# Scattering edge records from 812 columns without index checks, in a four-layer graph network kernel

**Profile.** One profiled execution on the slowest core, in us unless ns is written; L12 is line 12 of the kernel. 1 busy time (PEld: TensorE's weight loads), 2 busy tenths in 40 slices (PEclk: granted clock), 3 DMA queues, 4 the chain that ended last, 5 costly groups with the idle time before them and its releaser, 6 DMA issues. The chain is left out here.

```text
span 6993.8 us, 108716 instructions
## 1 busy us (share of the span) xinstructions
PE 3427.8 (49%) x33505; PEld 2686.3 (38%) x33640; DVE 3226.7 (46%) x6523; ACT 1340.9 (19%) x3067; POOL 4547.2 (65%) x4437
## 2 busy tenths in 40 slices
PE   0222222599999767754444444233333344444376
PEld 0222221355555466643344333222222333333365
DVE  6100000477777788885666666232344422222244
ACT  0000000122222145533444332000000122222100
POOL 4677777677777445537777772777777477777600
PEclk9999999555555555555555556666656677777788
DMA  5222221344444434423322323222211222222265
GB/s 100 83 81 80 84 79 56 115 129 131 129 125 132 111 123 138 138 78 75 76 74 74 74 74 92 61 52 52 51 48 48 51 74 76 73 74 77 74 161 138
DMA packets 343925, 622.99 MB, mean 89 GB/s; under 512 B 78949, under 2 KB 234503, under 8 KB 323760
## 3 DMA queue, kind: packets, MB, share of 16 engines
q1 hardware_dynamic: 198076, 331.89, 15.0%
q0 software_dynamic: 135616, 233.91, 14.6%
q10 hardware_dynamic: 10164, 56.28, 2.0%
HBM read 398.59 MB, written 225.12 MB: 89 GB/s over the span
## 5 line engine op out<-in xcount | busy, mean ns | idle before, releaser
L462 POOL DMA_INDIRECT ring<-node_rows,idx_ring x1664 | 1693.7, 1018 | 624.7 <-issue 521.5
L462 POOL DMA_INDIRECT ring<-rel_rows,idx_ring x832 | 818.2, 983 | 382.4 <-issue 381.2
L488 POOL DMA_INDIRECT messages<-ring,idx_ring x832 | 826.3, 993 | 326.7 <-issue 325.7
L1570 PE MATMUL PS<-ring,ohf 128*128 128x128 f32 x3328 | 598.9, 346 | 877.0 <-DMA ring<-rel_rows,idx_ring 699.7
L445 POOL DMA_INDIRECT records<-ring,idx_ring x832 | 809.3, 973 | 303.1 <-issue 262.6
L1570 PEld LDWEIGHTS PS<-ring,ohf 128*128 128x128 f32 x3328 | 538.6, 250 | 937.7 <-issue 931.0
L686 DVE TENSOR_REDUCE hbuf<-PS 128x1024 f32 (+1 forms) x416 | 505.4, 1223 | 167.2 <-PE PS L1449 138.3
L1362 PE MATMUL PS<-wea,scaled 128*128 128x8 f32 x832 | 186.0, 362 | 774.0 <-DVE ring L618 774.0
L838 DVE TENSOR_SCALAR ohf<-iota,rec 128x128 f32<-128x128 f32 x832 | 237.2, 366 | 709.9 <-PE PS L1570 700.8
L1449 PE MATMUL PS<-apartT,ohT 48*128 48x128 bf16 x3328 | 503.9, 305 | 55.3 <-issue 54.4
L1362 PEld LDWEIGHTS PS<-wea,scaled 128*128 128x128 f32 x832 | 181.3, 330 | 794.2 <-issue 731.7
(11 more groups left out here) (258 smaller groups left out, 7010.2 us busy)
## 6 DMA issues: line engine op xcount, KB each, us to landing
arena<-hotT_rows SPq DMA_DIRECT2D x156, 512.0 KB, 3.7
edge_rows<-ring SPq DMA_DIRECT2D x52, 1056.0 KB
ring<-edge_rows SPq DMA_DIRECT2D x52, 1056.0 KB, 4.9
messages<-att ACTq DMA_DIRECT2D x52, 1032.0 KB, 8.9
ring<-messages SPq DMA_DIRECT2D x52, 1032.0 KB, 5.7
ring<-node_rows,idx_ring POOLq DMA_INDIRECT x1664
hotT_rows<-arena SPq DMA_DIRECT2D x52, 512.0 KB, 3.0
arena<-in_edge_attr_dram SPq DMA_DIRECT2D x52, 492.0 KB
```

Source lines behind the costliest of these rows:

```text
L462: pool.indirect_dma_start(out=ring[:, h, t, 0:w], out_offset=None, in_=table, in_offset=bass.IndirectOffsetOnAxis(ap=idx_ring[:, h, t:t + ...
L488: pool.indirect_dma_start(out=messages[:, :], out_offset=bass.IndirectOffsetOnAxis(ap=idx_ring[:, h, t:t + 1], axis=0), in_=ring[:, h, t, ...
L1570: last = pe.matmul(PS[:, bass.ds(blocks[t] * D, D)], ohf[:, q % 2, t, :], ring[:, h, q * GT + t, 0:D], start=False, stop=True, skip_group_ ...
```

**Starting point.**

| | before |
|---|---|
| time, median of 3 runs | 7005.23 us (7004.22 to 7005.53) |
| span of the profiled execution, first to last instruction | 6993.8 us |
| mean granted TensorE clock, share of full speed | 0.671 |
| GpSimd busy | 4547.2 us (65%) |
| TensorE matmul busy | 3427.8 us (49%) |
| VectorE busy | 3226.7 us (46%) |
| records scatters, GpSimd busy | 809.3 us in 832, from 195.5 to 1266.5 us |
| messages scatters, GpSimd busy | 826.3 us in 832, from 5526.6 to 6616.2 us |

**Task.**

```python
edge_index = stack([src, dst])
x = layernorm(x + L0(x, edge_index, edge_attr_64, W_node, W_edge, a))   # attention per edge, softmax per target, weighted sum
x = layernorm(x + L1(x, edge_index, W_proj, att_src, att_tgt, bias))    # the same kind, without edge features
x = layernorm(x + L2(x, src, dst, edge_type_8, edge_weight1, W, b))     # relu(segment_sum((x @ W[type] + b[type])[src] * weight, dst))
x = layernorm(x + L3(x, edge_index, edge_type_24, weight))              # segment_sum(x[dst] * weight[type24], src)
```

**Patch.** The records loop works on 29 rounds of 2 x 14 columns, 812 columns in all, where it had 26 rounds of 2 x 16. With 812 edges on each partition, 127 partitions are full and the last one holds a single edge. The indirect scatters of both loops lose their bounds check. Both tables get twice as many rows; a padding slot's row number is now its own slot's number behind the part that is read. So the array of positions starts from a scan (one value for each slot) instead of a constant. The layers still work on 832 columns of records read back, and the messages loop still has 832 scatters.

```diff
+    RH = 14
+    RR = -(-E // (P * 2 * RH))
+    T0 = 2 * RH * RR
-    EFULL = E // T
-    EREST = E - EFULL * T
+    EFULL = E // T0
+    EREST = E - EFULL * T0
+    RHEAD = max(1, -(-EREST // (2 * RH)))
...
-    POS_PAD = float(P * 8192 + P - 1)
...
-        records = nc.dram_tensor("records", (ROWS, FW), fp32, kind=KIND).ap()
+        records = nc.dram_tensor("records", (2 * ROWS, FW), fp32, kind=KIND).ap()
-        messages = nc.dram_tensor("messages", (ROWS, MW), fp32, kind=KIND).ap()
+        messages = nc.dram_tensor("messages", (2 * ROWS, MW), fp32, kind=KIND).ap()
...
+        def pairs(q):
+
+            return min(4, RH // 2 - 4 * q)
...
-            last_row = pool.to_reg(ROWS - 1)
             def scatter_records(i, first):
                 for h in range(2):
                     hold(pool, "rec_staged", 2 * i + h + 1)
-                    for t in range(HALF):
+                    for t in range(RH):
                         pool.indirect_dma_start(
                             out=records[:, :], out_offset=bass.IndirectOffsetOnAxis(ap=idx_ring[:, h, t:t + 1], axis=0),
-                            in_=rec_ring(h)[:, t, :], in_offset=None,
-                            bounds_check=last_row, oob_is_err=False).then_inc(sem(f"rec_scattered{h}"), 16)
-
-            loop(pool, RINGS, scatter_records)
+                            in_=rec_ring(h)[:, t, :], in_offset=None).then_inc(sem(f"rec_scattered{h}"), 16)
+
+            loop(pool, RR, scatter_records)
...
                         pool.indirect_dma_start(
                             out=messages[:, :], out_offset=bass.IndirectOffsetOnAxis(ap=idx_ring[:, h, t:t + 1], axis=0),
-                            in_=ring[:, h, t, 0:MW], in_offset=None,
-                            bounds_check=last_row, oob_is_err=False).then_inc(sem(f"msg_scattered{h}"), 16)
+                            in_=ring[:, h, t, 0:MW], in_offset=None).then_inc(sem(f"msg_scattered{h}"), 16)
...
-            nc.vector.memset(posf, POS_PAD)
+            nc.vector.memset(pad_step, float(P))
+            nc.vector.tensor_scalar(pad_pos, tval[:, 0:1], float(T * P), float(T * P - 1), ALU.mult, ALU.add)
+            dve.drain()
+            nc.vector.tensor_tensor_scan(posf, zrow, pad_step.to_broadcast([P, T]), pad_pos, ALU.add, ALU.add)
...
                     for q in range(2):
...
-                        for j in range(4):
+                        for j in range(pairs(q)):
                             c = (4 * q + j) * 2 * KE
                             last = pe.transpose(bank(q, j * P, j * P + P), attr[:, h, c:c + 2 * KE], ident[:, :])
...
```

More of the change, by code:

```diff
@@ L72, in gnn_resnorm_kernel @@
     TG = TPAD // P
-    EFULL = E // T
-    EREST = E - EFULL * T
+    RH = 14
[4 more added lines that the diff above has]
+    RHEAD = max(1, -(-EREST // (2 * RH)))
+    assert T0 <= T and RHEAD < RR and RR > RINGS and RH % 2 == 0
     FW = 16
@@ L86, in gnn_resnorm_kernel @@
     XI = NB // XB
-    assert NB % XB == 0 and (P - 1) * T + 8192 >= ROWS
+    assert NB % XB == 0
     HUGE = 1.0e30
@@ L195, in gnn_resnorm_kernel @@
         blk_f = small[:, 4, 0:TG]
+        pad_pos, pad_step = small[:, 11, 4:5], small[:, 11, 5:6]
+        assert (2 * T + P * T) * P < 2 ** 24
         def rec_ring(h):
@@ L269, in gnn_resnorm_kernel @@
         xs3 = arena[:, 0:3 * NB * D // 2].bitcast(bf16).rearrange("p (k c) -> p k c", k=3)
-        msg_v = messages.rearrange("(p t) w -> p t w", t=T)
+        msg_v = messages[0:ROWS, :].rearrange("(p t) w -> p t w", t=T)
         msg_pat = att[:, :, :].rearrange("p t s -> p (t s)")[:, 0:HALF * MW].rearrange("p (t w) -> p t w", w=MW)
@@ L288, in _ @@
             for f, a in enumerate((src, dst, edge_type_8, edge_type_24, edge_weight.rearrange("e o -> (e o)"))):
-                to = raw[:, f, :] if f == 4 else raw[:, f, :].bitcast(i32)
-                sp.dma_start(to[0:EFULL, :], a[0:EFULL * T].rearrange("(p t) -> p t", t=T)).then_inc(sem("raw_loaded"), 16)
-                sp.dma_start(to[EFULL:EFULL + 1, 0:EREST], a[EFULL * T:E].rearrange("(o t) -> o t", o=1)).then_inc(sem("raw_loaded"), 16)
+                to = (raw[:, f, :] if f == 4 else raw[:, f, :].bitcast(i32))[:, 0:T0]
+                sp.dma_start(to[0:EFULL, :], a[0:EFULL * T0].rearrange("(p t) -> p t", t=T0)).then_inc(sem("raw_loaded"), 16)
+                sp.dma_start(to[EFULL:EFULL + 1, 0:EREST], a[EFULL * T0:E].rearrange("(o t) -> o t", o=1)).then_inc(sem("raw_loaded"), 16)
             sp.wait_ge(sem("xs_cleared"), 1)
@@ L299, in _ @@
             sp.dma_start(blk_dst[:, :], blk_rows[0:1, :]).then_inc(sem("blk_loaded"), 16)
-            ea_full = edge_attr[0:EFULL * T, :].rearrange("(p t) k -> p (t k)", t=T)
-            ea_rest = edge_attr[EFULL * T:E, :].rearrange("(o t) k -> o (t k)", o=1)
-            CW = HALF * KE
+            ea_full = edge_attr[0:EFULL * T0, :].rearrange("(p t) k -> p (t k)", t=T0)
+            ea_rest = edge_attr[EFULL * T0:E, :].rearrange("(o t) k -> o (t k)", o=1)
+            CW = RH * KE
             def attr_load(i, first):
@@ L310, in attr_load @@
                     c = (2 * i + h) * CW
-                    sp.dma_start(attr[0:EFULL, h, :], ea_full[:, bass.ds(c, CW)]).then_inc(sem(f"attr_loaded{h}"), 16)
-                    n = CW if not isinstance(i, int) or first else min(max(EREST * KE - c, 0), CW)
+                    sp.dma_start(attr[0:EFULL, h, 0:CW], ea_full[:, bass.ds(c, CW)]).then_inc(sem(f"attr_loaded{h}"), 16)
+                    n = min(max(EREST * KE - c, 0), CW) if isinstance(i, int) else 0
                     if n:
                         sp.dma_start(attr[EFULL:EFULL + 1, h, 0:n], ea_rest[:, bass.ds(c, n)]).then_inc(sem(f"attr_loaded{h}"), 16)
[L317 to L321, removed]
+            for i in range(RHEAD):
+                attr_load(i, i == 0)
+            with sp.Fori(RHEAD, RR) as i:
                 attr_load(i, False)
             for h in range(2):
-                sp.wait_ge(sem(f"rec_scattered{h}"), 16 * HALF * RINGS)
-            sp.dma_start(rec[:, :, :], records.rearrange("(p t) f -> p t f", t=T)).then_inc(sem("rec_loaded"), 16)
+                sp.wait_ge(sem(f"rec_scattered{h}"), 16 * RH * RR)
+            sp.dma_start(rec[:, :, :], records[0:ROWS, :].rearrange("(p t) f -> p t f", t=T)).then_inc(sem("rec_loaded"), 16)
             sp.wait_ge(sem("blk_loaded"), 16)
@@ L435, in _ @@
             for q in range(steps):
-                pool.dma_start(records.rearrange("(p s t) f -> p s t f", p=P, s=steps)[:, q, :, :], pat).then_inc(sem("rec_filled"), 16)
+                pool.dma_start(records[0:ROWS, :].rearrange("(p s t) f -> p s t f", p=P, s=steps)[:, q, :, :], pat).then_inc(sem("rec_filled"), 16)
             pool.wait_ge(sem("rec_filled"), 16 * steps)
-            last_row = pool.to_reg(ROWS - 1)
             def scatter_records(i, first):
@@ L610, in stage_records @@
                     if not first:
-                        dve.wait_ge(sem(f"rec_scattered{h}"), 16 * HALF * i)
+                        dve.wait_ge(sem(f"rec_scattered{h}"), 16 * RH * i)
                     elif h == 0:
                         dve.wait_ge(sem("rec_filled"), 16 * (T // HALF))
-                    t0 = bass.ds(k * HALF, HALF)
-                    nc.vector.tensor_copy(rec_ring(h)[:, :, 0:8], rec[:, t0, 0:8])
-                    nc.vector.tensor_copy(idx_ring[:, h, :], row_of[:, t0])
+                    t0 = bass.ds(k * RH, RH)
+                    nc.vector.tensor_copy(rec_ring(h)[:, 0:RH, 0:8], rec[:, t0, 0:8])
+                    nc.vector.tensor_copy(idx_ring[:, h, 0:RH], row_of[:, t0])
                     dve.wait_ge(sem("eatt_quad"), 2 * k + 2)
-                    nc.vector.tensor_copy(rec_ring(h)[:, :, F_EATT:F_EATT + H],
-                                          bank(2 + h, 0, HALF * H).rearrange("p (t h) -> p t h", h=H)).then_inc(sem("rec_staged"), 1)
-            loop(dve, RINGS, stage_records)
+                    nc.vector.tensor_copy(rec_ring(h)[:, 0:RH, F_EATT:F_EATT + H],
+                                          bank(2 + h, 0, RH * H).rearrange("p (t h) -> p t h", h=H)).then_inc(sem("rec_staged"), 1)
+            loop(dve, RR, stage_records)
             def split(f, parts):
@@ L1111, in _, with attr_copy @@
             act.wait_ge(sem("msg_pat_made"), 1)
-            def attr_copy(i, first):
+            def attr_copy(i, first, fill=True):
                 for h in range(2):
-                    act.dma_start(msg_v[:, bass.ds((2 * i + h) * HALF, HALF), :], msg_pat).then_inc(sem("msg_filled"), 16)
+                    if fill:
+                        act.dma_start(msg_v[:, bass.ds((2 * i + h) * HALF, HALF), :], msg_pat).then_inc(sem("msg_filled"), 16)
                     for q in range(2):
-                        n = 4 * i + 2 * h + q
+                        n, w = 4 * i + 2 * h + q, pairs(q) * P
                         act.wait_ge(sem("attr_transposed"), n + 1)
@@ L1121, in attr_copy @@
```

(14 more changed lines are left out.)

**Predicted.** The prediction took both scatter loops as bounded by GpSimd issuing indirect DMAs. Its terms, -25 (columns) - 46 (check) + 1.5 (scan), about -70 us, gave 6936 us, range 6925 to 6986.

**Effect.** New time over old: 1.0146, so slower.

The changed kernel takes 7100.32 us (median of 4 runs, 7099.23 to 7101.42), against 7004.73 us for the kernel before beside it. The ratio is 1.0146 (95% interval 1.0134 to 1.0158): slower by 1.5%, where 1% faster was forecast.

A forecast was written before the change was run, and what follows sets the result against it.

The forecast's parts named there:

- the smaller rounds stay hidden: Records loop: VectorE idles 1010.6 us for the scatters, so shorter half-rings, three extra rounds and seven-block TensorE work stay hidden.
- a sum of three terms: Whole kernel: fewer records columns, no bounds check and the position scan, -25 - 46 + 1.5, about -70 us.
- The slower end that the prediction had named: Both scatter loops: padding writes or the unchecked form lengthen each scatter by 0.03 us, giving about 7031 us; slower: chance 0.05.
- The columns: Records loop: twenty columns fewer, 20 x (0.972 + 0.30) = 25 us less, all on the path.
- The check: Scatters of both loops: dropping the bounds check saves 0.03 us each, 1644 x 0.03 = 46 to 49 us.
- The scan: Ranking ahead of the first scatter: 832-column scan replaces a memset, 1.95 against 0.75 us, adding about 1.5 us once.
- The padding writes: All scatters: 3,371 padding slots now write rows, 3% more descriptors, costing next to nothing.

**Why the prediction was wrong.**

The prediction took the two scatter loops as bounded by GpSimd, counted what a shorter loop and unchecked scatters save, and forecast 70 us less. The kernel became 1.46% slower. The cause is the loads: with 812 edges on a partition the edges fill 127 whole partitions instead of 123, and the same bytes take about two and a half times as long to 127 partitions as to 123 (116.3 us in place of 45.6 for the five edge arrays), their packets moving one at a time instead of three.

- **The step that failed** is the sentence that the smaller rounds stay hidden because VectorE idles 1010.6 us for the scatters, and a sum of three terms that has none for the loads. It looked at who waits for GpSimd and did not ask what the new layout does to the loads, which amounts to taking their time as unchanged. Instead VectorE's wait for the five edge arrays, ahead of everything, went from 35.6 to 106.3 us and the first scatter from 195.5 to 266.7 us (+71.2). In the loop a feature load came only every 20.5 us while 14 scatters need 17.6 (18.1 us once the clears of the messages table, which run beside the loads, had ended), so the loop lasted 1115.5 us in place of 1071.0 (+44.5). The messages loop gave back 16.8. The slower end that the prediction had named, longer scatters, did not come: they took 0.958 us in place of 0.972.
- **Shown by undoing it:** with every 127-partition load cut into one to 112 partitions and one to 15, and all else of the change kept, the kernel took 0.9875 of the time before, the first scatter started at 161.5 us and the loop took 1033.4 us. Against the changed kernel's 1.0146 that puts the price of the loads at about 2.7%, some 190 us.
- **Shown by doing it alone:** the kernel before with loads of 112 and 11 partitions took 0.9953 of its time, and with loads of 113 and 10 it took 1.0112. One partition more in the first part, with the same bytes and as many DMAs, lengthened VectorE's wait from 0.7 to 96.4 us.
- **The columns** were worth what was forecast. With fast loads on both sides 812 unchecked scatters take 1033.4 us and 832 checked ones 1070.0, 36.6 us less: 20 x 1.276 = 25.5 for the columns, which the prediction had as 25, and the rest for the check.
- **The check** was mis-sized by half. The whole 0.03 us between a checked scatter and an unchecked gather was put down to it. It is 0.014 us (0.972 against 0.958 us, and 0.972 again with a check put back), so 1644 x 0.014 = 23 us over both loops where 46 to 49 were forecast; putting it back cost 24.4 us. The other half, between 0.958 us for an unchecked scatter and 0.94 for an unchecked gather, is then not the check; what makes it no run shows.
- **The scan** in place of the memset was forecast at 1.5 us, and the first scatter starts 1.1 us later for it with fast loads (161.5 against 160.4 us). **The padding writes** were forecast at next to nothing: in the kernel that puts a check back and still writes all padding, a scatter takes the same 0.972 us as in the kernel before, which dropped it. (The 3,371 slots of the forecast are those of the messages loop; 812 columns have only 811 in the records loop.)
- **With fast loads on both sides** the change is worth 55.6 us (6955.17 to 6899.56) where 70 were forecast: 24.4 for the check and 31.2 for all else (6955.17 to 6923.94, with the check on both sides), of which the columns are 25.5 and some 6 us have no cause shown. The forecast of direction failed on the loads alone.

The trace of before held a warning. Its five loads of 400 KB to 123 partitions took 45.6 us, while a load of 6656 KB to 128 partitions, the table `records` read back, landed 18.8 us after its issue. So these loads were slow already for their bytes.

**What to carry to other kernels.**

When a change alters how data is laid on partitions, price every load and store whose partition count moves, not only the loop that gets shorter: equal bytes do not mean equal time. Here a load to 127 partitions was worth cutting into 112 and 15, and one to 123 into 112 and 11, for one more DMA; cut into 113 and 10 it became slower. The Trainium skill (DMA: Bandwidth & Descriptors, the section on why a DMA increments its semaphore by 16) gives the number of engines as the largest number up to 16 that divides the partition count; the times at 112, 113, 123 and 127 bear it out.

**What the runs showed of the hardware.**

- Partition counts of a SyncE load, by VectorE's wait for the same five arrays: 112 and 11 partitions 0.7 us, 123 partitions 35.6, 113 and 10 partitions 96.4, 127 partitions 106.3. The commonest number of packets of these arrays moving at once was 16, three, one and one.
- A load whose packets move one at a time also suffers from what runs beside it: a feature load to 127 partitions came every 20.5 us while ScalarE's clears of the messages table ran, and every 18.1 us (25 GB/s) after them.
- A slow load also holds its queue: issuing one took 0.25 us with 123 partitions and 5.4 us with 127 (medians), so what is behind it in the queue starts late: the load of the node features, behind the edge arrays, was issued at 102.6 us in place of 36.0.
- The bounds check of an indirect scatter of 128 rows costs GpSimd 0.014 us by the medians (with rows of 516 bytes 0.019 by the means, 0.989 against 0.970 us), and dropped or written padding makes no difference to GpSimd's time that shows.
